# Loading order of the low-rank factors, and gates carried as columns of the dispatched rows, in a one-core attention and mixture-of-experts layer

## The chip, the cores and the metric

One core of one Trainium2 chip runs the whole program. The metric is device time in microseconds of one execution, as the median of several runs; lower is better.

## What is computed

One transformer layer on x of shape (2, 1024, 512), in float32. First attention, whose four linear maps carry a low-rank update, then a normalisation; then a top-1 mixture of eight experts with a capacity of 256 tokens each, beside a shared feed-forward network, then a normalisation again.

```python
def lora_linear(x, W, b, Bm, Am):
    return x @ W.T + b + 0.5 * (x @ Bm.T) @ Am.T      # Bm: 16 x 512, Am: 512 x 16
q, k, v = (split(lora_linear(x, ...)) for each of q, k, v)          # 16 heads of 32
out = softmax(q @ k.T * SCALE) @ v
x = layernorm(x + lora_linear(join(out), Wo, bo, Bo, Ao))

probs = softmax(xt @ Wg); eidx = argmax(probs); gate = max(probs)
pos = position of the token among those of its expert; keep = pos < 256
flat = where(keep, eidx * 256 + pos, dropped)
xd = zeros(8 * 256, 512); xd[flat] = xt                            # dispatched rows
oe = (silu(xd_e @ W1_e) * (xd_e @ W3_e)) @ W2_e                    # for each expert e
out = oe[flat] * gate * keep + (silu(xt @ sw1) * (xt @ sw3)) @ sw2
x = layernorm(x + out)
```

## The kernel before, in words

Each engine has its own program, written out by hand, and semaphores tie the programs together. A float32 product is made of three TensorE products: both operands are split into a high part (written by ScalarE) and the rest (written by VectorE), and high times high, high times low and low times high are summed. So each operand passes TensorE or a DMA, then ScalarE, then VectorE, before a product can read it.

**The opening.** The 2048 tokens are 16 tiles of 128. A string, `FIRST_ORDER` (line 132), gives the order of the work on the first eight tiles, and every engine walks the same string and does its own part of each letter. `A` is one low-rank factor A: four transposes on TensorE (line 847), a scaled copy on ScalarE (L1283) and the rest on VectorE (L1570), which raises the count `a_lo`. `B` is one factor B: ScalarE (L1290), then VectorE (L1578, `b_lo`); TensorE has no part in it. `x` is one tile of x: four transposes (L836), ScalarE (L1277), VectorE (L1555, `x_lo`). `W` is a quarter of a weight matrix: four transposes (L868) and one product of B with A added in the same bank (L870), then ScalarE (L1300) and VectorE (L1590, `w_lo`). `V` is one tile of v: twelve products (L895), then VectorE adds the bias (L1600) and GpSimd stores it (L713). The matrices come in the order v, k, q, o (`W_ORDER`). The waits that matter: `W` of matrix n waits for `a_lo` and `b_lo` of n + 1 factors (lines 854 and 855); `V` of tile t waits for `x_lo` of t + 1 tiles (line 886); the transposes of the factors wait for `a_wide`, which VectorE raises after it has waited for the loads of all four A factors (lines 1560 to 1563).

The loads: ScalarE's queue issues the four A factors and the five copies of v's B (lines 1307 to 1310). SyncE's queue issues x tile 0, v's weights in two halves, x tile 1, k's weights, the fifteen copies of the other B factors, two bias columns, x tiles 2 and 3, the bias row of v, and so on (lines 446 to 460).

After the opening come the projections of q and k, 16 halves of attention (TensorE without a pause), the output projection, the normalisation, and the routing: a chain of small VectorE operations (lines 1826 to 1865), in which the gate is the reciprocal of the summed exponentials (L1845).

**The gates.** GpSimd scatters the rows of 16 tiles to `xd_d` in DRAM (L794), then the 16 columns of gates to `gate_d` (L800). SyncE loads the gates back as one tile of 128 x 16 (L678). The experts run after half of the shared network. In expert e, ScalarE takes the result of expert e - 1 out of the banks and scales it by its gates in the same instruction, with an address out of a register (`take_oe`, L1503), and, after step 3 of 6, takes the transposed rows of expert e + 1 (`slots_hi`, L1468). SyncE loads those rows (`load_slots`, L666) once TensorE has transposed the rows that the buffer held (`xd_t`).

Of the kernel before, what the change touches and what calls it, by code (L numbers as in the profile page):

```python
# [23 lines left out]
F32 = mybir.dt.float32  # L24
# [7 lines left out]
P = 128  # L32
# [13 lines left out]
E = 8  # L46
CAP = T // E
F = 704
# [83 lines left out]
FIRST_ORDER = "AAAAB xx WWWW B V x WW V x WW B V x WW V x WW V x B V x V V".replace(" ", "")  # L132
# [110 lines left out]
def emit(nc, ctx, x, W, bias, bo, Bm, Am, Wg, W1, W3, W2, sw1, sw3, sw2, out):  # L243
# [16 lines left out]
    xd_d = nc.dram_tensor("xd_d", [E * CAP, D], F32).ap()  # L260
    gate_d = nc.dram_tensor("gate_d", [E * CAP, 1], F32).ap()
# [56 lines left out]
    rows_a = early("rows_a", [P, NT // 2, D], F32)  # L318
    freed = early.at
    at = [[early(f"at{i}{s}", [P, DC, P], FR) for s in ("hi", "lo")] for i in range(4)]  # L320
    wo = [early(f"wo{s}", [P, DC, D], FR) for s in ("hi", "lo")]
    xr = [early(f"xr{i}", [P, D], F32) for i in range(4)]
    early_end = early.at
    bo_bc = early("bo_bc", [P, D], F32)
# [3 lines left out]
    ln_v, ln_s, ln_r, ln_t, ln_scale, ln_shift = (early(f"ln_{n}", [P, NT], F32) for n in ("v", "s", "r", "t", "scale", "shift"))  # L328
    mid = Arena(nc, small_at - V_BYTES, overlay)
    raw2 = [mid(f"raw2_{i}", [P, D], F32) for i in range(2)]  # L330
    r3 = {n: mid(f"r3_{n}", [P, NT, E], F32) for n in ("lg", "d", "ex", "c", "oh", "s0", "s1", "io")}
    r2 = {n: mid(f"r2_{n}", [P, NT], F32) for n in ("mx", "sm", "gate", "em", "ps", "keep", "flat", "t")}
# [7 lines left out]
    gate_sb = mid("gate_sb", [P, E * CAP // P], F32)  # L340
    wide = Arena(nc, overlay, sum_at)
    rows_b = wide("rows_b", [P, NT // 2, D], F32)
    w13 = [[wide(f"w13_{c}{s}", [P, 2, DC, P], FR) for s in ("hi", "lo")] for c in range(2)]
    late = Arena(nc, sum_at, nc.sbuf_usable_end)
    raw13 = [late(f"raw13_{i}", [P, 2, DC, P], F32) for i in range(2)]
    w13 += [[late(f"w13_{c}{s}", [P, 2, DC, P], FR) for s in ("hi", "lo")] for c in (2, 3)]
    xdi = [late(f"xdi{i}", [P, D], F32) for i in range(2)]
# [10 lines left out]
    last_hid = xdi[0][:].bitcast(FR)  # L358
# [12 lines left out]
    def rows(t):  # L371

        return (rows_a if t < NT // 2 else rows_b)[:, t % (NT // 2)]

    def a_bank(n):

        return bank[(7, 6, 3, 2)[n]]
# [34 lines left out]
    def _(sp):  # L412
# [5 lines left out]
        def load_b(m):  # L418

            for r in range(0, RSTACK, RANK):  # L420
                sp.dma_start(lora_b[r:r + RANK, m], Bm[m]).then_inc(sem("b_ld"), 16)
# [23 lines left out]

        load_x(0, 1)
        load_w(0)
        load_x(1, 2)
        load_w(1)
        for m in W_ORDER[1:]:  # L450
            load_b(m)
# [3 lines left out]
        load_x(2, 4)  # L455
        sp.dma_start(bv_bc[:], bias[2].rearrange("(o d) -> o d", o=1).to_broadcast([P, D])).then_inc(sem("bv_ld"), 16)
# [103 lines left out]
        def clear(i):  # L560

            if i == 0:
                sp.wait_ge(sem("zeros"), 1)
                sp.dma_start(gate_d.rearrange("(p n) o -> p (n o)", p=P), zeros[:, 0:E * CAP // P]).then_inc(sem("gate_zero"), 16)
            n = E * CAP // P // len(ZERO_HALVES)
            sp.dma_start(xd_d.rearrange("(p n) (a b) -> p (n a) b", p=P, a=8)[:, i * n * 8:(i + 1) * n * 8, :],
                         zeros[:].unsqueeze(1).to_broadcast([P, n * 8, D // 8])).then_inc(sem("xd_zero"), 16)
# [91 lines left out]
        def load_slots(e):  # L659

            for j in range(2):
                r = value(e * CAP + j * P)
                if not (isinstance(e, int) and e == 0):
                    turned = value(e * 2 + (j - 1))
                    sp.wait_ge(sem("xd_t"), turned)
                sp.dma_start(xdi[j][:], xd_d[bass.ds(r, P), :]).then_inc(sem(f"xd_ld{j}"), 16)  # L666
# [6 lines left out]
        for i in range(4):  # L673
# [27 lines left out]
    def _(po):  # L701
# [89 lines left out]
        po.wait_ge(sem("xd_zero"), 16 * len(ZERO_HALVES))  # L791
# [1203 lines left out]
```

## Time and profile before

| | us |
|---|---|
| Median of 3 runs (lowest to highest) | 1065.14 (1064.82 to 1065.73) |
| The profiled execution, its time | 1065.65 |
| Its span in the profile | 1064.0 |
| TensorE busy | 1031.2 (97%) |
| VectorE busy | 727.8 (68%) |
| ScalarE busy | 551.6 (52%) |
| GpSimd busy | 544.8 (51%) |

The span runs from the first to the last instruction that the profiler saw; the execution's time lies 1.65 us above it. Busy time is the union of an engine's instructions; PE is TensorE's matmul, PEld its load of weights, DVE VectorE, ACT ScalarE, POOL GpSimd, SP SyncE; a q behind a name is that engine's sequencer, which issues DMAs. An engine that is busy 97% of the time is not at its peak for all of it. "Idle before" names the instruction that released the engine.

### The profile page before, as it was taken

To read this page: it belongs to the slowest core of one execution; us is meant where nothing else is said; L and a number is where in the kernel's file an instruction comes from. 1 tells how busy PE (TensorE), PEld (TensorE's weight loads), DVE (VectorE), ACT (ScalarE), POOL (GpSimd) and SP (SyncE) were. 2 spreads that over 40 slices of the span, in tenths; PEclk is the share of its full clock that TensorE was granted. 3 is DMA by queue.
4 is the path that set the end of the run, shared out by engine and by line. 5 is a ranking of instruction groups with operands and counts; after the bars stand their busy time and mean duration, and the time that the engine had idled before them with its cause. 6 is when DMAs were issued, how large, how long until landed. Compare 5 with 4: busy or idle time off the path is not lost.

```text
span 1064.0 us, 16137 instructions
## 1 busy us (share of the span) xinstructions
PE 1031.2 (97%) x5570; PEld 722.1 (68%) x5570; DVE 727.8 (68%) x1206; ACT 551.6 (52%) x970; POOL 544.8 (51%) x309
## 2 busy tenths in 40 slices
PE   6999999999999999999999998999999999999996
PEld 5877546465554555555446566788899999998884
DVE  4549877878788788887888459633566666664164
ACT  3311565656666565665665652522465565663116
POOL 2200788998888988888988852173000000004500
PEclk9999999999999999999999999999999999999998
DMA  8944431534327252331443465272367777765604
GB/s 269 323 124 146 119 91 50 128 82 127 92 53 180 54 134 58 80 100 51 96 161 101 140 192 165 69 233 57 98 204 228 227 215 226 229 202 121 98 1 158
DMA packets 162181, 145.74 MB, mean 137 GB/s; under 512 B 42481, under 2 KB 125681, under 8 KB 161856
## 3 DMA queue, kind: packets, MB, share of 16 engines
q1 hardware_dynamic: 154720, 128.62, 43.4%
q0 software_dynamic: 6656, 15.93, 5.4%
q8 instruction: 39, 0.64, 0.2%
q10 hardware_dynamic: 736, 0.30, 0.1%
q14 instruction: 30, 0.25, 0.1%
HBM read 84.70 MB, written 35.67 MB: 113 GB/s over the span
## 4 chain that ended last, share of the span: by engine, by line
PE 79%; DVE 9%; ACT 4%; DMA 3%; issue 3%; SPq 1%; ACTq 0%; DVEq 0%
PE bank L829 15%; PE bank L987 13%; PE bank L1000 12%; PE bank L935 11%; PE bank L923 8%; PE bank L1135 8%; PE bank L895 3%; PE bank L1045 3%; PE bank L1012 3%; DMA raw<-in_L_ffn_W_dram 3%; DVE w2lo L1778 1%; DVE mx L1637 1%; DVE sa L1785 1%; PE bank L836 1%; DVE xTlo L1555 1%
## 5 line engine op out<-in xcount | busy, mean ns | idle before, releaser
L1368 ACT ACTIVATE prob<-bank 128x512 f32<-128x512 f32 x512 | 289.8, 597 | 188.3 <-PE bank L987 179.2
L1637 DVE TENSOR_REDUCE mx<-bank 128x1 f32<-128x512 f32 x512 | 325.2, 680 | 75.8 <-PE bank L935 72.8
L758 POOL TENSOR_TENSOR psum<-psum,prob 128x1024 f32<-128x1024 f32 x156 | 366.7, 2385 | 0.0
L987 PE MATMUL bank<-Qs,Ks 97*128 97x512 f32 x512 | 208.6, 423 | 0.9 <-DMA Qs<-mrow 0.9
L935 PE MATMUL bank<-Ks,Qs 96*128 96x512 f32 x512 | 184.6, 405 | 3.5 <-DMA Qs<-plane_qhi 1.5
L987 PEld LDWEIGHTS bank<-Qs,Ks 97*128 97x128 f32 x512 | 94.2, 188 | 106.3 <-ACT prob L1368 74.3
L1000 PE MATMUL bank<-prob,V 128*32 128x512 f32 x1024 | 131.4, 602 | 0.0
L935 PEld LDWEIGHTS bank<-Ks,Qs 96*128 96x128 f32 x512 | 96.9, 189 | 49.6 <-DVE mx L1637 21.8
L808 POOL DMA_DIRECT2D oe_d<-oe_sb x16 | 8.7, 545 | 231.3 <-ACT oe_sb L1503 230.2
L758 POOL TENSOR_TENSOR psum<-prob,prob 128x1024 f32<-128x1024 f32 x32 | 76.1, 2398 | 62.9 <-ACT prob L1368 33.8
L923 PE MATMUL bank<-xThi,Wsl 128*128 128x512 f32 x256 | 98.4, 396 | 0.8 <-DVE plane_klo L1627 0.8
L1785 DVE TENSOR_TENSOR sa<-bank,sa 128x256 f32<-128x256 f32 (+1 forms) x72 | 36.8, 511 | 68.3 <-ACT sa L1445 67.8
L1445 ACT ACTIVATE sa<-bank 128x256 f32<-128x256 f32 (+1 forms) x72 | 32.4, 450 | 96.5 <-PE bank L829 93.7
L1695 DVE RECIPROCAL bank<-bank 128x128 f32<-128x128 f32 x64 | 60.6, 953 | 8.6 <-PE bank L1012 8.5
L923 PEld LDWEIGHTS bank<-xThi,Wsl 128*128 128x128 f32 x256 | 48.3, 189 | 11.2 <-issue 1.0
L1000 PEld LDWEIGHTS bank<-prob,V 128*32 128x32 f32 x1024 | 22.8, 108 | 44.9 <-issue 32.6
L713 POOL DMA_DIRECT2D v_d<-v_sb x16 | 8.9, 556 | 83.3 <-DVE v_sb L1600 83.3
L923 PE MATMUL bank<-xTlo,Wsl 128*128 128x512 f32 x128 | 50.5, 394 | 0.0
L1778 DVE TENSOR_TENSOR w2lo<-raw,w2hi 128x512 fp32r<-128x512 f32 (+1 forms) x60 | 41.1, 686 | 0.8
L1449 ACT ACTIVATE hid0hi<-sa 128x256 fp32r<-128x256 f32 (+1 forms) x36 | 17.6, 490 | 45.8 <-DVE sa L1785 45.8
L1135 PE MATMUL bank<-w2hi,hid0hi 128*128 128x512 f32 x96 | 39.2, 408 | 1.6 <-ACT oe_sb L1503 1.0
L1449 ACT ACTIVATE hid1hi<-sa 128x256 fp32r<-128x256 f32 (+3 forms) x35 | 17.0, 485 | 42.4 <-DVE sa L1785 42.4
(257 smaller groups left out, 2078.4 us busy)
## 6 DMA issues: line engine op xcount, KB each, us to landing
raw<-in_L_ffn_W_dram SPq DMA_DIRECT2D x120, 256.0 KB, 3.5
Ks<-plane_khi SPq DMA_DIRECT2D x64, 128.0 KB, 2.6
Qs<-plane_qhi SPq DMA_DIRECT2D x64, 128.0 KB, 2.3
raw<-in_L_ffn_sw_dram SPq DMA_DIRECT2D x30, 256.0 KB, 3.7
xin<-in_L_attn_x_dram SPq DMA_DIRECT2D x16, 256.0 KB, 6.0
v_d<-v_sb POOLq DMA_DIRECT2D x16, 256.0 KB, 3.7
Ks<-plane_klo SPq DMA_DIRECT2D x32, 128.0 KB, 2.5
Qs<-plane_qlo SPq DMA_DIRECT2D x32, 128.0 KB, 2.3
```

The source lines that it names most:

```text
L758: po.tensor_tensor(psum[:, pr], (prob[0] if kc == 1 else psum)[:, pr], prob[kc % RING][:, pr], ALU.add).then_inc(sem("sum_done"), 1)
L829: mm = nc.tensor.matmul(dst, lhs(a, dc), rhs(b, dc), start=dc == 0 and k == 0, stop=dc == DC - 1 and k == 2)
L923: mm = nc.tensor.matmul(pj, Wsl[:, m, a, dc, :], xT[p][:, dc, cols], start=dc == 0 and k == 0, stop=dc == DC - 1 and k == 2)
L935: mm = nc.tensor.matmul(dst, Qs[b][0:96, hh, q0:q0 + P], Ks[b][0:96, hh, part * 512:part * 512 + 512], start=True, stop=True)
L987: nc.tensor.matmul(score_at(v, i), Ks[v.b][0:97, hh, kc * P:(kc + 1) * P], Qs[v.b][0:97, hh, v.hf * HALF:(v.hf + 1) * HALF], start=True, s ...
L1000: mm = nc.tensor.matmul(ov[hh * HD:(hh + 1) * HD, :], V[b][:, kc % KC, hh * HD:(hh + 1) * HD], prob[kc % RING][:, hh, :], start=kc == 0, s ...
L1135: mm = nc.tensor.matmul(bank[4 + i], lhs[:, i * P:(i + 1) * P], w2[p][:, c, :], start=c == 0 and k == 0, stop=c == FC - 1 and k == len(pro ...
L1368: ACTV(prob[kc % RING][:, hh, :], score_at(v, i), ACT.Exp, scale=SCALE).then_inc(sem("exp_done"), 1)
L1637: ins = RED(mx[(hf + ahead) % 2][:, 4 * hh + qt, part:part + 1], src, AX.X, ALU.max)
L1695: nc.vector.reciprocal(part, part).then_inc(sem("rden"), 1)
L1778: TT(w2[1][p0:P, c], raw2[c % 2][p0:P, :], f32(w2[0][p0:P, c]), ALU.subtract).then_inc(sem("conv2"), 1)
L1785: TT(sa[r][p0:P, 0:width], gated[p0:P, 0:width], sa[r][p0:P, 0:width], ALU.mult).then_inc(sem("h_done"), 1)
```

## The change

In the opening, the A factor of v is the first load on SyncE's queue and has a count of its own; A and B of k are the only loads that stay on ScalarE's queue; B of v goes to SyncE's queue behind v's weights, the bias row of v behind it, then x tile 1, A of q and o, k's weights, x tiles 2 and 3, and then B of q and o and the bias columns. `FIRST_ORDER` changes: only the first A and B and x tile 0 stand before the four W of v; the other three A stand behind V tile 0, and every later x stands one place later against the V's. The banks and waits of the factors are fitted to this.

In the second part, a row of the rows' buffers and of `xd_d` is 514 elements in place of 512. VectorE writes the reciprocal into both extra columns (two instructions), the scatter of the rows carries them, and the scatter of the gates, its zeroing and its load fall away. When ScalarE takes the transposed rows of an expert, it first copies the gates of these 128 rows out of column 512 into one of four columns of `gate_sb`; `take_oe` reads a fixed column. The rows' buffer is free for the next load only after that copy, so `load_slots` waits for `xd_hi` (ScalarE) in place of `xd_t` (TensorE). The layout of the buffers around the rows moves.

```diff
+ROW = D + 2
-FIRST_ORDER = "AAAAB xx WWWW B V x WW V x WW B V x WW V x WW V x B V x V V".replace(" ", "")
+FIRST_ORDER = "AB x WWWW V AAA x B WW V x WW V B x WW V x WW V x B V x V x V".replace(" ", "")
-    xd_d = nc.dram_tensor("xd_d", [E * CAP, D], F32).ap()
-    gate_d = nc.dram_tensor("gate_d", [E * CAP, 1], F32).ap()
+    xd_d = nc.dram_tensor("xd_d", [E * CAP, ROW], F32).ap()
...
-        return bank[(7, 6, 3, 2)[n]]
+        return bank[(7, 7, 3, 2)[n]]
...
+        first = W_ORDER[0]
+        sp.dma_start(lora_c[:, first], Am[first].rearrange("(p c) r -> p c r", c=DC)).then_inc(sem("lora_first"), 16)
         load_x(0, 1)
         load_w(0)
+        load_b(first)
+        sp.dma_start(bv_bc[:], bias[2].rearrange("(o d) -> o d", o=1).to_broadcast([P, D])).then_inc(sem("bv_ld"), 16)
         load_x(1, 2)
+        for m in W_ORDER[2:]:
+            sp.dma_start(lora_c[:, m], Am[m].rearrange("(p c) r -> p c r", c=DC)).then_inc(sem("lora_ld"), 16)
         load_w(1)
-        for m in W_ORDER[1:]:
+        load_x(2, 4)
+        for m in W_ORDER[2:]:
             load_b(m)
         for m in (1, 0):
             sp.dma_start(bcol[:, m:m + 1],
                          bias[m][0:P].rearrange("(p o) -> p o", o=1)).then_inc(sem("qk"[m] + "_ld"), 16)
-        load_x(2, 4)
-        sp.dma_start(bv_bc[:], bias[2].rearrange("(o d) -> o d", o=1).to_broadcast([P, D])).then_inc(sem("bv_ld"), 16)
         load_x(4, 6)
...
                 if not (isinstance(e, int) and e == 0):
                     turned = value(e * 2 + (j - 1))
-                    sp.wait_ge(sem("xd_t"), turned)
+                    sp.wait_ge(sem("xd_hi"), turned)
-        sp.wait_ge(sem("gate_put"), 16 * NT)
-        sp.dma_start(gate_sb[:], gate_d.rearrange("(n p) o -> p (n o)", p=P),
-                     allow_slow_non_contiguous=True).then_inc(sem("gate_ld"), 16)
...
-                                  in_=rows(t), in_offset=None, bounds_check=E * CAP - 1,
+                                  in_=rows_gate(t), in_offset=None, bounds_check=E * CAP - 1,
-        po.wait_ge(sem("gate_zero"), 16)
-        for t in range(NT):
-            po.indirect_dma_start(out=gate_d, ...
...
+        def a_factor(n):
             pe.wait_ge(sem("a_wide"), n + 1)
+            if n > 1:
+                pe.wait_ge(sem("w_lo"), DC)
...
-                elif k >= 2:
-                    pe.wait_ge(sem("a_lo"), 4)
...
-        for m in W_ORDER:
-            ac.dma_start(lora_c[:, m], Am[m].rearrange("(p c) r -> p c r", c=DC)).then_inc(sem("lora_ld"), 16)
+        second = W_ORDER[1]
+        ac.dma_start(lora_c[:, second], Am[second].rearrange("(p c) r -> p c r", c=DC)).then_inc(sem("lora_second"), 16)
         for r in range(0, RSTACK, RANK):
-            ac.dma_start(lora_b[r:r + RANK, W_ORDER[0]], Bm[W_ORDER[0]]).then_inc(sem("b_ld_first"), 16)
+            ac.dma_start(lora_b[r:r + RANK, second], Bm[second]).then_inc(sem("b_ld_second"), 16)
...
                 ac.wait_ge(sem("xd_t"), e * 2 + (j + 1))
+                ACTV(gate_sb[:, 2 * k + j:2 * k + j + 1], xdi[j][:, D:D + 1], ACT.Copy)
...
-        def take_oe(after):
+        def take_oe(after, k):
...
-                     scale=gate_sb[:, bass.ds(after * 2 - 2 + i, 1)]).then_inc(sem("oe_rdy"), 1)
+                     scale=gate_sb[:, 2 * k + i:2 * k + i + 1]).then_inc(sem("oe_rdy"), 1)
...
-        ac.wait_ge(sem("gate_ld"), 16)
...
+        widen(0)
...
             elif w == "V":
                 if t == 0:
+                    for m in (1, 2, 3):
+                        widen(m)
                     ve.wait_ge(sem("bv_ld"), 16)
...
-        link(nc.vector.reciprocal(r2["gate"][:], r2["sm"][:]))
+        for i, part in enumerate((rows_a, rows_b)):
+            total = r2["sm"][:, i * (NT // 2):(i + 1) * (NT // 2)].unsqueeze(2).to_broadcast([P, NT // 2, ROW - D])
+            link(nc.vector.reciprocal(part[:, :, D:ROW], total))
```

`widen(n)` is the copy of factor A number n into its wide form (L1562 of before), now with a wait for that factor's load alone; q and o share one count.

## Rows read from the trace of the kernel before

**Rows 1.** The page's chain that ended last, shares of the span by engine.
```profile
PE 79%; DVE 9%; ACT 4%; DMA 3%; issue 3%; SPq 1%; ACTq 0%; DVEq 0%
```

**Rows 2.** Busy time by stretch; first stretch and length, then engines, PEclk, DMA, GB/s.
```profile
0.00:9.54 9.54, 0.00 (x0) 0.03 (x1) 0.41 (x3) 1.49 (x2) 5.67 (x10) 1.00 0.82 255
...
18.04:48.00 29.96, 29.96 (x160) 24.98 (x159) 17.93 (x27) 10.63 (x19) 8.73 (x23) 1.00 0.98 324
```

**Rows 3.** Waits of the first 30 us: us in total, times, longest.
```profile
DVE lora_a L1562 <- DMA lora_c<-in_L_attn_Ao_dram: 9.1, 1, 9.1
```

**Rows 4.** Timeline of TensorE in the opening: start, us, what, [idle before <-releaser].
```profile
9.54 3.61 PE L847 MATMUL bank<-ident,lora_a 128*80 128x128 f32 x16 [9.54 <-DVE lora_a L1562]
...
15.31 0.63 PE L868 MATMUL bank<-ident,w_raw 128*128 128x128 f32 x4 [0.85 <-DVE as__98 L1570]
...
18.04 0.39 PE L895 MATMUL bank<-wvhi,xThi 128*128 128x512 f32 x1
...
20.85 0.60 PE L836 MATMUL bank<-ident,xin 128*128 128x128 f32 x4
21.28 0.60 PE L868 MATMUL bank<-ident,w_raw 128*128 128x128 f32 x4
...
22.63 0.39 PE L895 MATMUL bank<-wvhi,xThi 128*128 128x512 f32 x1
```

**Rows 5.** The chain in order of time, the piece behind V tile 7.
```profile
48.58 2.81 PE bank L923 x12
```

**Rows 6.** Timeline of ScalarE in the opening.
```profile
13.68 0.62 ACT L1290 ACTIVATE bs<-lora_b 80x512 fp32r<-80x512 f32 x1
...
21.48 0.60 ACT L1277 ACTIVATE xThi<-bank 128x512 fp32r<-128x512 f32 x1 [2.13 <-PE bank L836]
```

**Rows 7.** Timeline of VectorE in the opening.
```profile
14.53 0.68 DVE L1578 TENSOR_TENSOR bs<-lora_b,bs 16x512 fp32r<-16x512 f32 x1
...
22.11 0.69 DVE L1555 TENSOR_TENSOR xTlo<-bank,xThi 128x512 fp32r<-128x512 f32 x1 [0.30 <-ACT xThi L1277]
22.79 0.69 DVE L1590 TENSOR_TENSOR w_stage0lo<-bank,w_stage0hi 128x512 fp32r<-128x512 f32 x1
```

**Rows 8.** DMA issues, one at a time: queue, count, KB each, us to landing.
```profile
lora_c<-in_L_attn_Av_dram ACTq DMA_DIRECT2D x1, 32.0 KB, 2.9
...
w_raw<-in_L_attn_Wv_dram SPq DMA_DIRECT2D x1, 512.0 KB, 8.2
...
lora_b<-in_L_attn_Bv_dram ACTq DMA_DIRECT2D x1, 32.0 KB, 7.0
```

**Rows 9.** Timeline of SyncE's queue: the issue of the second half of v's weights.
```profile
1.85 0.51 SPq L431 DMA_DIRECT2D w_raw<-in_L_attn_Wv_dram  x1
```

**Rows 10.** SyncE's queue up to 5.4 us, then to 10.05 us: packets, MB, share.
```profile
q1 hardware_dynamic: 830, 0.95, 58.7%
...
q1 hardware_dynamic: 1697, 2.30, 71.7%
```

**Rows 11.** Transposes of x, first 60 us: ns shortest/median/longest, first and last start.
```profile
L836 PE MATMUL bank<-ident,xin x48: 270/272/421, 12.9 to 56.7; 128*128 128x128 f32 x48
```

**Rows 12.** Timeline of TensorE between the normalisation and the logits.
```profile
658.76 0.84 PE L836 MATMUL bank<-ident,rows_b 128*128 128x128 f32 x4 [2.64 <-DVE xTlo L1555]
```

**Rows 13.** Busy time by stretch, behind rows 12 (columns as in rows 2).
```profile
660.00:664.00 4.00, 3.69 (x16) 2.78 (x14) 3.77 (x13) 1.38 (x4) 0.00 (x0) 0.69 0.00 0
```

**Rows 14.** Timeline of VectorE in the routing chain.
```profile
681.91 0.07 DVE L1848 MEMSET r_s<- 128x8 f32 x1 [0.25 <-PE bank L1182]
```

**Rows 15.** Timeline of SyncE's queue: the load of the gates.
```profile
751.20 0.43 SPq L678 DMA_DIRECT2D gate_sb<-gate_d  x1
```

**Rows 16.** Busy time by stretch, one expert (columns as in rows 2).
```profile
820.00:844.60 24.60, 24.60 (x176) 22.91 (x176) 16.70 (x27) 15.45 (x30) 1.22 (x3) 1.00 0.75 227
```

**Rows 17.** Waits of TensorE, 760 to 970 us.
```profile
PE bank L1135 <- ACT oe_sb L1503: 1.0, 4, 0.3
```

**Rows 18.** Timeline of ScalarE: a small operation.
```profile
659.14 0.21 ACT L1396 ACTIVATE ln_s<-ln_v 128x4 f32<-128x4 f32 x1 [2.28 <-DVE ln_v L1735]
```

More of the change, by code:

```diff
@@ L317, in emit @@
     early = Arena(nc, region, small_at - V_BYTES)
-    rows_a = early("rows_a", [P, NT // 2, D], F32)
+    rows_a = early("rows_a", [P, NT // 2, ROW], F32)
     freed = early.at
[L320 to L324, printed above, removed]
+    at = [[early(f"at{i}hi", [P, DC, P], FR)] for i in range(4)]
+    for i in range(3):
+        at[i].append(early(f"at{i}lo", [P, DC, P], FR))
     wg_raw = early("wg_raw", [P, DC, E], F32)
@@ L328, in emit @@
     ln_v, ln_s, ln_r, ln_t, ln_scale, ln_shift = (early(f"ln_{n}", [P, NT], F32) for n in ("v", "s", "r", "t", "scale", "shift"))
+    early.at = region + 2 * HG * L * 4
+    wo = [early(f"wo{s}", [P, DC, D], FR) for s in ("hi", "lo")]
+    xr = [early(f"xr{i}", [P, D], F32) for i in range(4)]
+    at[3].append(early("at3lo", [P, DC, P], FR))
+    early_end = early.at
+    bo_bc = early("bo_bc", [P, D], F32)
     mid = Arena(nc, small_at - V_BYTES, overlay)
@@ L339, in emit @@
     ln2_v, ln2_s, ln2_r, ln2_t, ln2_scale, ln2_shift = (mid(f"ln2_{n}", [P, NT], F32) for n in ("v", "s", "r", "t", "scale", "shift"))
-    gate_sb = mid("gate_sb", [P, E * CAP // P], F32)
-    wide = Arena(nc, overlay, sum_at)
-    rows_b = wide("rows_b", [P, NT // 2, D], F32)
+    gate_sb = mid("gate_sb", [P, 4], F32)
+    wide = Arena(nc, overlay, sum_at + 4 * NT // 2 * (ROW - D))
+    rows_b = wide("rows_b", [P, NT // 2, ROW], F32)
     w13 = [[wide(f"w13_{c}{s}", [P, 2, DC, P], FR) for s in ("hi", "lo")] for c in range(2)]
-    late = Arena(nc, sum_at, nc.sbuf_usable_end)
+    late = Arena(nc, wide.at, nc.sbuf_usable_end)
     raw13 = [late(f"raw13_{i}", [P, 2, DC, P], F32) for i in range(2)]
     w13 += [[late(f"w13_{c}{s}", [P, 2, DC, P], FR) for s in ("hi", "lo")] for c in (2, 3)]
-    xdi = [late(f"xdi{i}", [P, D], F32) for i in range(2)]
+    xdi_pair = late("xdi", [P, 2, ROW], F32)
+    xdi = [xdi_pair[:, i] for i in range(2)]
     late_at = late.at
@@ L563, in clear @@
                 sp.wait_ge(sem("zeros"), 1)
[L564 to L567, printed above, removed]
+            width = D // 8
+            total = E * CAP // P * ROW // width
+            n = total // len(ZERO_HALVES)
+            flat = xd_d.rearrange("(p n) d -> p (n d)", p=P)
+            sp.dma_start(flat[:, i * n * width:(i + 1) * n * width].rearrange("p (a b) -> p a b", b=width),
+                         zeros[:].unsqueeze(1).to_broadcast([P, n, width])).then_inc(sem("xd_zero"), 16)
+            if i == 0:
+                rest = flat[:, n * len(ZERO_HALVES) * width:]
+                sp.dma_start(rest, zeros[:, 0:rest.shape[1]]).then_inc(sem("xd_zero"), 16)
         def load_wo():
@@ L843, in _ @@
         pe.wait_ge(sem("const"), 2)
-        for n in range(4):
+        def a_factor(n):
             pe.wait_ge(sem("a_wide"), n + 1)
+            if n > 1:
+                pe.wait_ge(sem("w_lo"), DC)
             for c in range(DC):
@@ L1455, in steps @@
                 if c == 0 and between is not None:
-                    take_oe(between)
+                    take_oe(*between)
                 if c == turned_after and slots is not None:
@@ L1503, in take_oe @@
                 ACTV(oe_sb[i][:], bank[4 + i], ACT.Copy,
-                     scale=gate_sb[:, bass.ds(after * 2 - 2 + i, 1)]).then_inc(sem("oe_rdy"), 1)
+                     scale=gate_sb[:, 2 * k + i:2 * k + i + 1]).then_inc(sem("oe_rdy"), 1)
         def expert(e, k, first=False, last=False):
-            steps(e * FC + 2 * FC, CAP, (e + 1, e * FC + FC), (e + 2, e * FC + 2 * FC), between=None if first else e,
+            steps(e * FC + 2 * FC, CAP, (e + 1, e * FC + FC), (e + 2, e * FC + 2 * FC), between=None if first else (e, 1 - k),
                   slots=None if last else (e + 1, 1 - k, bank[6:8]))
         steps(FC, 512, None, (1, FC), turned_after=FC - 1, slots=(0, 0, bank[0:2]))
-        ac.wait_ge(sem("gate_ld"), 16)
         expert(0, 0, first=True)
@@ L1518, in _ @@
         expert(E - 1, 1, last=True)
-        steps((E + 2) * FC, 512, (E + 1, (E + 1) * FC), None, between=E)
+        steps((E + 2) * FC, 512, (E + 1, (E + 1) * FC), None, between=(E, 1))
         def normalised(start, stop):
```

37 lines of the change are left out of this document (20 added, 17 removed).

## The prediction

> **What bounds the kernel now.** I read the page's chain first: nearly four fifths of the span lie on TensorE [rows 1]. So the change matters where TensorE stands still or would begin to, and the busy time by stretch says where to look: it does nothing for the first 9.54 us and then, from 18.04 to 48, is busy for all of 29.96 us [rows 2]. The waits name what held the start: VectorE waited 9.1 us for the last of the four A factors [rows 3]. In TensorE's timeline the reader sees the four factors take 3.61 us, an idle 0.85 us ahead of the first W at 15.31, V tile 0 at 18.04, x tile 2 at 20.85, two W at 21.28 and V tile 1 at 22.63 [rows 4]; the chain has V tile 7 end at 48.58 [rows 5]. That second wait is worth a look: it is put down to the A factors, but a W needs B too, and VectorE finished B at 14.53 + 0.68 = 15.21, just 0.1 ahead of the W [rows 4, 7]. The first W hangs on **B**, not on A alone.
>
> Two prices come from this stretch. A W starts 15.31 - 13.68 = 1.63 us after ScalarE takes up B [rows 4, 6]. An x tile that TensorE starts to transpose at 20.85 is taken by ScalarE at 21.48 and by VectorE from 22.11 to 22.80 [rows 4, 6, 7]; with the same 0.1 us to reach TensorE, V of a tile can start **2.05 us after its x**. Before the change nobody feels this, as x of tile t + 1 is transposed ahead of V of tile t: 2.8 us of products lie between.
>
> **The change, part by part. First the start.** A of v goes out first; the same load on the other queue took 2.9 us [rows 8], so its transposes can start near 4.2 and x tile 0 follows. But the first W needs B of v, whose five copies now stand on SyncE's queue behind A, x tile 0 and both halves of v's weights, 1.34 MB. The nearest row is the second half of those weights: issued at 1.85, landed 8.2 us later, at 10.05 [rows 8, 9]. The queue moved 2.30 - 0.95 = 1.35 MB between 5.4 and 10.05 us, 0.29 MB per us [rows 10]; the 0.16 MB of B add 0.55 us. I take 10.6. Bounds: its 1.50 MB cannot have passed before 5.4 + 0.55 / 0.29 = 7.3; and the last copy, the ninth load at about 0.5 us an issue [rows 9] and so issued near 5.0, took 7.0 us in the old place [rows 8], which gives 12.0. With 0.1 to wake ScalarE, the first W starts at 10.6 + 0.1 + 1.63 = 12.3 in place of 15.31, so A and x tile 0 are early for nothing.
>
> The Trainium skill, DMA: Bandwidth & Descriptors, section Queues, rings and completion order, says that each DMA engine takes turns between the queues that have work, and takes one queue's descriptors in their order; so B loses its turn beside the weights and stands behind them. With the page's 358 GB/s the 1.5 MB would be in at about 6.3 us, an estimate, and the sum would be near +6 in place of +10.5; that the old second half of the weights landed at 10.05 speaks against the figure.
>
> Next the clock. The granted clock stands at 1.00, the 2.4 GHz level, in all of this stretch [rows 2], but a transpose of x took up to 421 ns from 12.9 on and 272 at the median [rows 11], and the four factors' took 3.61 / 4 = 0.90 us each [rows 4] where a later four take 21.28 - 20.85 = 0.43. So TensorE's first work, from 9.54 past 12.9, ran at half speed, and hid it behind factors. Later a row shows the same after idleness: 2.64 us of waiting at 658.76 [rows 12], then a granted clock of 0.69 on average [rows 13]. In the new order TensorE pauses from about 6 to 12.3, so the W start slow again. Four W take 18.04 - 15.31 = 2.73 us at full speed; I charge 2.0 us more (bounds 0 and 2.73). V tile 0 starts at 12.3 + 2.73 + 2.0 = 17.0 and ends 2.81 us later (20.85 - 18.04), at 19.8.
>
> On this the Trainium skill, TensorE: Matmul & The Clock Gate, Part 1, says that the throttled state is the default and that activity lifts it. By the granted clock of rows 2 alone the W would cost nothing extra and the sum would be 2 us less.
>
> **Second, the three A behind V tile 0.** They now cost TensorE 3 x 0.43 = 1.3 us, and x tile 1 0.43, so it is through at 21.5. But the next W, of k, needs k's B, and B stands behind three A and an x on ScalarE and VectorE. From V's end at 19.8: 0.63 us until ScalarE has the first A (21.48 - 20.85), 0.63 more until VectorE has it (22.11 - 21.48), five VectorE steps (A, A, A, x, B) at 22.79 - 22.11 = 0.68, and 0.1: 24.6. **TensorE idles for 3.1 us** where before B was done under V tile 0. Loads are not late here: k's weights, due at 24.6, are still issued early, and SyncE has no wait among these issues. V tile 1 starts two W later (22.63 - 21.28 = 1.35), at 25.95.
>
> **Third, every x stands one place later.** Now V of tile t follows its own x. For tiles 2 and 4 two W lie between: 0.43 + 1.35 = 1.78 of the 2.05 us are covered, 0.27 are lost each. Tile 3 has B of q between, which VectorE takes behind the bias of V tile 2 and ahead of x: V's result reaches VectorE 0.27 us after its end (about as here), then bias, B and x at 0.68 each and 0.1, 2.43 in all, so 0.65 lost. Tiles 5, 6 and 7 have nothing between: 2.05 - 0.43 = 1.62 lost each. In all 0.27 x 2 + 0.65 + 1.62 x 3 = **6.05 us**. From V tile 1 to the end of tile 7 it took 48.58 - 22.63 = 25.95 us [rows 4, 5], without a pause; now 25.95 + 0.43 (x tile 2, which lay ahead before) + 6.05. The end is 25.95 + 32.4 = 58.4 against 48.58: **+9.8 us**.
>
> What follows is the projections, paced by TensorE and by stacks that wait on them, and then attention. Each piece waits for the one ahead of it; I find no wait that would swallow the shift. The bias row, the other factors and the later x tiles are issued ahead of their need, and on GpSimd only the stores of v move.
>
> **Fourth, the gates.** Gone are 16 scatters of gates on GpSimd and their load; that load was issued at 751.20 [rows 15], ahead of the first expert, and held nobody, so I give no gain. Added: a second reciprocal in the routing chain. The old one ends 0.25 us before the next step is released [rows 14]; the second costs about that, so +0.1. The rows grow by 8 bytes of 2048; scatter and loads have tens of us, so 0. SyncE's new wait for ScalarE holds the loads of an expert's last weights, which are queued behind it, by two ScalarE operations; they are needed a step later, 0. The scatter's end comes no later. In an expert TensorE is busy for 24.60 of 24.60 us [rows 16] and waited 1.0 us in all for ScalarE's taking of results [rows 17]. Two copies per expert are added to ScalarE; a small operation takes 0.21 us [rows 18]. If ScalarE paces the loop, 7 experts x 2 x 0.21 = +2.9; if the fixed address ends the wait, -1.0. I take +0.6, nearer the row of a TensorE without idle time.
>
> The sum is +9.8 + 0.1 + 0.6 = **+10.5 us**. Against the profiled execution's 1065.65 that is 1076.15; it lies 0.5 above the median of the runs, 1065.14, so for the median I say **1075.6**.
>
> **The rivals.** *B lands early.* If B is in by 7.3 us the first W starts at 9.0, 3.3 us sooner; if its pause also leaves the clock up, 2.0 more. That gives +5.2 to +7.2, 1070.3 to 1072.3. For it: less stands in the queues, since k's weights go out 4 us later. Against: the landing at 10.05. Chance 0.17 for +3 to +8.
>
> *The clock falls a second time.* The 3.1 us of idle time ahead of k's W is longer than the 2.64 of rows 12, behind which the clock was at 0.69. Then two W and the start of V run at half speed, +2.0, and pauses of 1.62 us at tiles 5 to 7 may add as much: 1077.6 to 1080. Against: the 2.64 had a shorter pause just before it. Chance 0.12.
>
> *Faster.* ScalarE's register-addressed scaling is what paces the experts, and a fixed address shortens each by 1.5 us: 8 x 1.5 = 12, so 1065.14 + 9.9 - 12 = 1063.0. It decides from 1.5 us on per expert, where it beats the opening's loss by more than 0.2%. For it: TensorE waits for just this instruction. Against: 1.0 us in all, and no idle time to take. Chance 0.05.
>
> *No net change.* The opening's delay does not reach the end, because the stretch behind it waits for something else, and the earlier first W gives nothing: 1065 to 1067. For it: VectorE, not TensorE, holds the start of attention. Against: VectorE's work there waits for the same projections. Chance 0.04.
>
> **How the numbers follow.** The forecast, +8 to +12.5, has the remaining 0.62. The range takes in the early landing from +4.9 and the second fall of the clock up to +14: 1070.0 to 1079.1. Left out are the last two rivals and the ends of the others, some 0.18. About 0.2%, 2.1 us, is what a measurement of this kernel can tell from no change. Faster 0.05, same 0.04, slower 0.91.
>
> **What would show it.** Right: the factor's transposes near 4 to 5 us, an idle TensorE until about 12, released by B on VectorE; 3 us idle ahead of k's first W, released by B again; pauses of about 1.6 us ahead of V 5, 6 and 7, released by the x tiles' rest; V tile 7 ending near 58; experts at 24.6 to 25 us. Wrong: a first W before 10, V's without pauses, or an expert below 24.3 us.

## The result and the profile after

| | before | after |
|---|---|---|
| Median of the runs, us (lowest to highest) | 1064.40 (1063.71 to 1065.73, 8 runs) | 1079.04 (1074.20 to 1080.23, 7 runs) |
| The profiled execution, its time | 1065.65 | 1077.68 |
| Its span | 1064.0 | 1076.1 |
| TensorE busy | 1031.2 | 1035.1 |

The changed kernel is slower: ratio 1.0128, interval 1.0112 to 1.0145. The forecast was 1075.6 in a range of 1070.0 to 1079.1; the median lies 3.4 us above the forecast and 0.06 us below the range's upper end, and three of the seven runs lie above the range. The two profiled executions differ by 12.0 us. The other executions of the changed kernel are spread over 6 us and have no trace here, so what follows explains the 12.0 first.

In the page's chain by engine, which answers to [rows 1], TensorE's share has risen from 79% to 87%. The share doesn't say where the time was lost:

```profile
PE 87%; DVE 7%; issue 2%; ACT 2%; DMA 1%; SPq 0%; POOL 0%; ACTq 0%; DVEq 0%; POOLq 0%
```

The chain in order of time, around V tile 7 [rows 5]:

```profile
55.92 0.45 PE bank L847 x4
56.37 0.02 issue
56.40 0.60 ACT xThi L1293
57.00 0.02 issue
57.03 0.70 DVE xTlo L1571
57.73 0.04 issue
57.77 3.07 PE bank L908 x12
60.84 2.81 PE bank L939 x12
```

This piece is the loss in small: an x tile is transposed, ScalarE takes its high half, VectorE its low half, and only then may V start. Tile 7 ends at 60.84 where it ended at 48.58 before: 12.26 us, as much as the whole difference of the two spans (12.1). Behind it the two profiles take about the same time, 1015.3 and 1015.4 us. That doesn't mean that nothing was added there: run 1 finds some 2 us that the gates cost behind V tile 7, and this execution is a short one, 1.4 us under the median of the changed kernel.

TensorE's timeline of the opening [rows 4] shows where the 12.26 us arise:

```profile
6.82 1.05 PE L862 MATMUL bank<-ident,lora_a 128*80 128x128 f32 x4 [6.82 <-DVE lora_a L1581]
7.66 1.06 PE L847 MATMUL bank<-ident,xin 128*128 128x128 f32 x4
11.66 1.09 PE L881 MATMUL bank<-ident,w_raw 128*128 128x128 f32 x4 [2.94 <-issue]
...
16.81 0.63 PE L908 MATMUL bank<-wvhi,xThi 128*128 128x512 f32 x1
...
19.90 1.47 PE L862 MATMUL bank<-ident,lora_a 128*80 128x128 f32 x12
21.21 0.60 PE L847 MATMUL bank<-ident,xin 128*128 128x128 f32 x4
24.60 1.09 PE L881 MATMUL bank<-ident,w_raw 128*128 128x128 f32 x4 [2.79 <-issue]
...
35.13 0.60 PE L847 MATMUL bank<-ident,xin 128*128 128x128 f32 x4
36.84 0.63 PE L881 MATMUL bank<-ident,w_raw 128*128 128x128 f32 x4 [1.10 <-issue]
...
47.94 0.50 PE L908 MATMUL bank<-wvhi,xThi 128*128 128x512 f32 x1 [1.41 <-DVE xTlo L1571]
```

Four things are to be seen. The first W starts at 11.66 in place of 15.31, after idleness. The four W take 16.81 - 11.66 = 5.15 us, where they took 2.73. Ahead of k's first W TensorE is idle for 2.79 us, and ahead of q's first W (36.84) for 1.10. And V tiles 5, 6 and 7 are each preceded by 1.41 us of idleness. Added up against the kernel before, V tile 0 ends 0.95 us earlier, the way from there to V tile 1 takes 5.5 us longer, V tiles 1 to 4 with what stands between them 2.2, and tiles 5 to 7 with their x 5.5. The view blames "issue" for the W's; who is late is read on VectorE, in its timeline [rows 7]:

```profile
3.03 3.65 DVE L1581 COPY lora_a<-lora_c 128x192 f32<-128x192 f32 x1 [3.03 <-POOL lora_a L731]
...
10.87 0.68 DVE L1597 TENSOR_TENSOR bs<-lora_b,bs 16x512 fp32r<-16x512 f32 x1 [1.66 <-ACT bs L1306]
...
23.82 0.68 DVE L1597 TENSOR_TENSOR bs<-lora_b,bs 16x512 fp32r<-16x512 f32 x1
...
36.06 0.68 DVE L1597 TENSOR_TENSOR bs<-lora_b,bs 16x512 fp32r<-16x512 f32 x1
```

The low halves of the three B factors end at 11.55, 24.50 and 36.74, each 0.10 to 0.11 us ahead of the W that stood idle. All three W's hang on B. Busy time by stretch (columns as in [rows 2]) shows the clock:

```profile
11.66:16.81 5.15, 5.15 (x21) 4.51 (x22) 2.41 (x4) 1.79 (x3) 0.00 (x0) 1.00 1.02 311
24.60:27.19 2.59, 2.59 (x10) 2.32 (x11) 0.41 (x1) 0.60 (x1) 0.00 (x0) 0.50 0.00 0
```

In the second row the granted clock is 0.50, the 1.2 GHz level, and two W take 2.59 us instead of 1.35: the clock fell in the 2.79 us of idleness ahead of them. In the first row the column still says 1.00, yet the W run at the same half rate; there only the durations tell it, as in the kernel before, whose first transposes took up to 421 ns [rows 11].

In the routing chain the second reciprocal is there, and the step behind it starts without waiting [rows 14]; in VectorE's timeline:

```profile
693.57 0.25 DVE L1869 RECIPROCAL rows_a<-r_sm 128x16 f32<-128x16 f32 x1
693.86 0.25 DVE L1869 RECIPROCAL rows_b<-r_sm 128x16 f32<-128x16 f32 x1
694.18 0.07 DVE L1872 MEMSET r_s<- 128x8 f32 x1
```

### The profile page after: what moved, and what is told of

It reads as the page before. It is cut to its first block, busy times and chain, and to the rows that moved or that the text cites. A ratio compares the mean times of both kernels' runs of the same rounds, so it can differ in the third digit from the quotient of the medians.

```text
span 1076.1 us, 16114 instructions
## 1 busy us (share of the span) xinstructions
PE 1035.1 (96%) x5570; PEld 724.1 (67%) x5570; DVE 731.2 (68%) x1207; ACT 553.1 (51%) x986; POOL 528.4 (49%) x293
## 4 chain that ended last, share of the span: by engine, by line
PE 87%; DVE 7%; issue 2%; ACT 2%; DMA 1%; SPq 0%; POOL 0%; ACTq 0%; DVEq 0%; POOLq 0%
PE bank L840 20%; PE bank L1003 13%; PE bank L1016 12%; PE bank L951 11%; PE bank L1151 10%; PE bank L939 8%; PE bank L908 3%; PE bank L1061 3%; PE bank L1028 3%; DVE mx L1659 1%; PE bank L847 1%; DVE xTlo L1571 1%; PE bank L881 1%; DMA raw<-in_L_ffn_W_dram 1%; DVE st L1750 1%
```

## The experiments

All ratios are against the kernel before, measured on the same chip; "V tile 7" is its end by the chain in order of time (48.58 us before, 60.84 after).

| run | median, us | ratio (interval) | V tile 7, us |
|---|---|---|---|
| gates only | 1066.92 | 1.0019 (1.0005 to 1.0034) | 47.88 |
| opening only | 1075.06 | 1.0108 (1.0085 to 1.0131) | 58.15 |
| x ahead | 1071.80 | 1.0069 (1.0047 to 1.0091) | 52.19 |
| k's B early | 1074.48 | 1.0092 (1.0071 to 1.0113) | 56.76 |
| v's B on ScalarE's queue | 1075.73 | 1.0113 (1.0085 to 1.0141) | 56.67 |
| the same, K cleared later | 1076.34 | 1.0109 (1.0078 to 1.0141) | 60.73 |
| all of the opening | 1065.92 | 1.0013 (1.0001 to 1.0024) | 49.16 |
| the same, warmed | 1064.67 | 1.0004 (0.9990 to 1.0018) | 46.24 |
| opening only, mended and warmed | 1063.28 | 0.9986 (0.9975 to 0.9997) | 45.69 |
| places only | 1064.87 | 1.0006 (0.9995 to 1.0018) | 48.54 |
| weights at 64 bytes | 1078.26 | 1.0124 (1.0098 to 1.0149) | 62.18 |

**1. The two halves of the change.** Each half was put on the kernel before by itself; the diffs are the two halves of the one shown above, split between the opening (loads, factors, order) and the gates (rows of 514 columns, their tiles, scatter and scaling). In the opening's half alone three of the counts share a semaphore with a later one, as there are too few.

> The kernel before with the second half of the change alone: the gates as two more columns of the dispatched rows, their own copy, scatter and load gone, every load and the order of the opening as before. Theory (the whole loss lies in the opening's order): 0 to +0.7 us against the kernel before, V tile 7 ends at 48.6 us as before, and the expert stretch and the routing chain come out as in the changed kernel. Rival (the gate part carries a share of the loss, hidden behind the opening's shift): +2 us or more, with a wait that the kernel before does not have between 640 and 1000 us.

> The kernel before with the first half of the change alone: the loads, the factors' separate counts and the new order of the opening; gates by their own scatter and load as before. Theory: +12 to +15 us against the kernel before, the same as the whole change within 1 us, V tile 7 ends at 60.7 us. Rival (the gate part carries a share, or the two parts trouble each other): at least 2 us away from the whole change.

The opening alone costs 1.08%, the gates 0.19%; the sum, 1.27%, is the change's 1.28%. So the opening carries some five sixths of the loss, but the theory's bound for the gates, +0.7, is exceeded: +2.0 us (0.5 to 3.6). V tile 7 came 0.7 us earlier than in the kernel before in the profiled execution, so those 2 us lie behind it. The profiles point the same way: from the first projection behind V tile 7 to the last matmul it takes 1002.6 to 1004.7 us, 1003.8 on average, in the four of this study without gates in the rows, and 1004.5 to 1007.3, 1005.7 on average, in the nine with them. These averages mix in something else, though: from 655 to 680 us the granted clock is 0.93 in seven of the nine and in two of the four, and 1.00 in the others. So the price rests on the medians of this run; in run 5 the same opening with and without the gates in the rows differs by 1.4 us in the medians, with intervals that overlap. The greater part of the profiles' difference sits in the looped experts; run 6 looks for it.

In the opening alone TensorE again stood idle for 2.8 us ahead of k's first W, but the two W and the V tile behind it ran at full rate, which saves 1.5 us (1.2 and 0.2). V tile 0 ended 1.2 us earlier too, 0.4 of it by an earlier first W. So V tile 7 ends 2.7 us earlier than in the changed kernel.

**2. x ahead of V.** Every x tile from 2 on stands ahead of the V tile before its own, and q's B ahead of V tile 2:

```diff
-"AB x WWWW V AAA x B WW V x WW V B x WW V x WW V x B V x V x V"
+"AB x WWWW V AAA x B WW x V WW x B V WW x V WW x V x B V x V V"
```

> The changed kernel with one edit: from V tile 2 on every x tile is transposed ahead of the V tile before it instead of right ahead of its own, so that its high and low half are taken off PSUM while a V tile runs (q's B moves with it, to the place ahead of V tile 2). Theory: each V that waits on VectorE's low half of its own x loses that wait: 1.41 us at V tiles 5, 6 and 7, about 0.3 at V tiles 2 and 4, 1.1 at q's first W and about 0.3 at V tile 3, in all 6 to 7 us; V tile 7 ends at 54 us, 5.5 us above the kernel before. Rival (the x tiles' or W's transfers land late, and the order of transposes only shows it): less than 2 us gained, and the idle time moves to a wait on a DMA.

V tile 7 ends at 52.19, 8.65 us earlier. 1.5 of it are the clock, which stayed up here behind the idle 2.79 us. From k's first W to V tile 7 it takes 52.19 - 24.39 = 27.8 us; the opening alone, whose clock stayed up too, needs 58.15 - 23.39 = 34.8. The order, with q's B moved along, is worth 7.0 us in the opening. TensorE's timeline, with no idle time ahead of q's first W (33.58):

```profile
24.39 0.63 PE L881 MATMUL bank<-ident,w_raw 128*128 128x128 f32 x4 [2.79 <-issue]
...
29.00 0.60 PE L881 MATMUL bank<-ident,w_raw 128*128 128x128 f32 x4
...
33.58 0.60 PE L881 MATMUL bank<-ident,w_raw 128*128 128x128 f32 x4
```

The wait list has no wait for xTlo left up to V tile 7, and no wait for a DMA took its place, so the rival of late transfers falls.

**3. k's B ahead of V tile 0.**

```diff
-"AB x WWWW V AAA x B WW V ..."
+"AB x WWWW B V AAA x WW V ..."
```

> The changed kernel with one edit: k's B factor is widened ahead of V tile 0, instead of behind the three A's and x tile 1. Theory: k's first W no longer waits for VectorE's low half of B and starts at 21.6 to 22.0 us instead of 24.60 (2.6 to 3.0 us gained); and because PE no longer stands idle there, the granted clock of the two W's stays at full speed (another 1.3 us): V tile 7 ends 3.9 to 4.3 us earlier, at 56.5. Rival a (the clock falls for another reason): 2.6 to 3.0 us gained only, with a granted clock of 0.50 in the W's as before. Rival b (k's B or W has not landed by then): under 1 us, and the first W waits for a DMA.

k's first W starts at 21.35, a little ahead of the 21.6 expected, and the two W run at full rate. V tile 7 ends 4.08 us earlier, inside the theory's 3.9 to 4.3, but with luck: 0.56 of it is not the edit's, as V tile 0 had ended at 19.34 in place of 19.90. The remaining 3.5 fall short of the theory, which left out a new wait of V tile 1 for the low half of its x:

```profile
21.35 0.66 PE L881 MATMUL bank<-ident,w_raw 128*128 128x128 f32 x4
...
23.28 0.50 PE L908 MATMUL bank<-wvhi,xThi 128*128 128x512 f32 x1 [0.36 <-DVE xTlo L1571]
```

Whether the clock falls is not settled by the idle time alone. Of the six profiles with 2.8 us idle ahead of k's W, it fell in three (the changed kernel, K cleared later, weights at 64 bytes) and stayed in three (opening only, x ahead, v's B on ScalarE's queue); where the idle time was gone it fell in none. Nor did it fall behind 2.62 us of idleness at 671.05 in the changed kernel, where the granted clock is 1.00 from 672.3 to 676.3, though it had fallen there before [rows 12, 13]. What decides between the two is open. The price varies too. In the changed kernel the fall cost 1.24 us at the two W and 0.24 at V tile 1; in the kernels with K cleared later and with weights at 64 bytes the clock stayed down for most of V tile 1, which took 4.4 us in place of 2.8. This is V tile 1 with K cleared later (columns as in [rows 2]):

```profile
25.70:30.10 4.40, 4.40 (x13) 3.42 (x12) 0.98 (x2) 0.60 (x1) 1.06 (x4) 0.60 0.79 231
```

So the fall costs 1.5 to 2.9 us and can be part of the spread between runs; the runs without a trace don't show it.

**4. When the first W can start.** v's B is issued first on ScalarE's queue, k's B takes its place on SyncE's; in the second kernel GpSimd also waits for VectorE's copy before it clears the row of K.

```diff
-        load_b(first)
+        load_b(second)
...
+        for r in range(0, RSTACK, RANK):
+            ac.dma_start(lora_b[r:r + RANK, W_ORDER[0]], Bm[W_ORDER[0]]).then_inc(sem("b_ld_first"), 16)
...
-        po.wait_ge(sem("as_zero"), 1)
+        po.wait_ge(sem("a_wide"), 1)
         po.memset(f32(Ks[0][96:97, :, :]), 1.0).then_inc(sem("ks_ones"), 1)
```

> The changed kernel with two loads exchanged between queues: v's B factor is issued first thing on ScalarE's queue (1.0 to 3.4 us) and k's B in v's old place on SyncE's (2.9 to 5.3 us), behind v's weights. Theory (the first W waits for v's B, which on SyncE's queue is issued 1.9 us later and lands behind 1 MB of weights): B is there by 7, the first W then waits for VectorE's low half of A (9.22 in the changed kernel) and of B after it, and starts at 10.0 us instead of 11.66; the whole kernel gains 1.5 to 2 us against the changed kernel. Rival (the first half of v's weights, not B, sets the start): first W stays at 11 us or later and the idle time there ends on the weights.

> As the kernel with v's B on ScalarE's queue, and GpSimd clears the row of K only once VectorE has widened v's A. Theory (the widening copy took 3.65 us instead of 0.25 because GpSimd's clearing of K ran beside it): the copy takes 0.2 to 0.3 us, PE's first transposes start at 3.6 to 4.2 us instead of 6.82, v's A is ready by 7, and the first W starts at 8.2 to 8.8 us, bound by B's landing and its two halves: 1.2 to 1.8 us earlier than without this edit, about 3 us ahead of the changed kernel. Rival a (the copy is slow because it is the engine's first, or waits for v's A): it still takes over 3 us. Rival b (v's weights land later than B): the first W stays near 10 us.

The first W started at 10.04 in the first kernel, as expected: ScalarE took B up at 8.40, behind A, and the start was bound by A's low half and B's right behind it. The kernel's time, 1.13% above the kernel before, is not told apart from the changed kernel's 1.28%. In the second, VectorE's copy took 0.26 us in place of 3.65, so the cause of the slow copy is shown. VectorE's timeline, then GpSimd's:

```profile
3.03 0.26 DVE L1581 COPY lora_a<-lora_c 128x192 f32<-128x192 f32 x1 [3.03 <-POOL lora_a L731]
5.94 0.69 DVE L1589 SCALAR_TENSOR_TENSOR as__98<-bank,as__98 16x512 fp32r<-16x512 f32 x1 [2.65 <-ACT as__98 L1299]
```

```profile
3.35 3.51 POOL L733 MEMSET Ks<- 1x4096 f32 x1 [0.35 <-DVE lora_a L1581]
```

But the first W came at 10.44, not at 8.2 to 8.8, so that price was wrong: B itself was now late, as ScalarE's timeline shows.

```profile
9.00 0.63 ACT L1306 ACTIVATE bs<-lora_b 80x512 fp32r<-80x512 f32 x1 [3.09 <-DMA lora_b<-in_L_attn_Bv_dram]
```

From the end of the last of B's five issues to its use it took 10.21 - 5.27 = 4.9 us in the changed kernel, behind the weights on one queue, and 9.00 - 3.40 = 5.6 alone on the other: B's place behind 1 MB of weights cost the last copy, for which ScalarE waits, nothing that shows. The place did cost the copies ahead of it: the median of the five landed 5.4 us after its issue behind the weights and 3.5 alone. What moving B bought is its earlier issue. That V tile 7 went back to 60.73 in the second kernel, 4.1 us behind the first, is mostly the fall of the clock shown in run 3 (2.9 us).

**5. All of it, and the clock.** The opening's edits together, and then 20 transposes of the identity into a bank that the first W overwrites, between x tile 0 and that W.

```diff
-"AB x WWWW V AAA x B WW V x WW V B x WW V x WW V x B V x V x V"
+"AB x WWWW B x V AAA WW x V WW x B V WW x V WW x V x B V x V V"
```

```diff
+                if k == 0:
+                    for _ in range(20):
+                        nc.tensor.transpose(bank[4][:, 0:P], ident[:], ident[:])
                 weights(k // DC, k % DC, k % DC + 1)
```

> The changed kernel with the edits on the opening taken together: v's B on ScalarE's queue, K cleared behind the widening, every x tile one place ahead of the V tile that needs its bank's turn, k's and q's B ahead of the V tile before their W's. Theory (the loss is made of these waits and nothing else in the opening): first W at 8.2 to 8.8 us, no wait of PE for VectorE's low half of x or of B from there on, V tile 7 ends at 43 to 46 us (48.6 in the kernel before, 60.7 in the changed one), and the kernel comes to 1060 to 1064 us where the kernel before has 1065: 2 to 5 us faster than it. Rival (the earlier start only uncovers the transfers: k's and q's weights and the x tiles come from the same queue): PE waits for DMA on k's weights or x, and V tile 7 ends at 47 us or later.

> The kernel with the opening's edits taken together, and 20 transposes of the identity into an unused PSUM bank between x tile 0 and the first W, where PE stands idle for 4.5 us; their result is not used. Theory (the first four W's and the start of V tile 0 run at half rate, 5.16 us for the four where the kernel before takes 2.73, because PE stood idle ahead of them, while in the kernel before 16 transposes of A's and two of x ran there): the four W's take 2.7 to 3.2 us, V tile 7 ends 2 to 2.5 us earlier than without the transposes, first W within 0.5 us of 10.7. Rival a (the W's are slow by something else, as the loads that run beside them): they still take 5 us, and the time does not change. Rival b (transposes do not raise the clock, only matmuls with sums do): the same as rival a, with the transposes themselves at 262 ns to the last.

> The first half of the change alone with the same edits and the 20 transposes: the opening's loads and order mended, gates by their own scatter and load as before. Theory: the mended and warmed opening ends 2 us ahead of the kernel before (V tile 7 at 46 to 47 us against 48.6) and the gate part's 2 us are not paid: 1061 to 1063 us, 2 to 4 us faster than the kernel before. Rival (the gate part costs nothing, its 2 us were chance): within 1 us of the kernel with the same opening and the gates in the rows.

Together the edits take 11.7 us of the opening back, but not more: V tile 7 ends at 49.16, not at 43 to 46, and the time is 1065.92, not 1060 to 1064. The rival's sign is right and its mechanism is not: from the first W to V tile 7 TensorE waits only 0.5 us, for VectorE's low half of A. What eats the early first W (10.68 against 15.31, 4.6 us) is mostly work that the kernel before does ahead of its first W: the three later A (1.3 us) and x tile 1 (0.9), then that 0.5, and above all four W at half rate (2.4). The stretch of the four W, without and with the transposes ahead of them:

```profile
10.68:15.84 5.16, 5.16 (x21) 4.43 (x22) 2.42 (x4) 1.79 (x3) 0.00 (x0) 1.00 1.03 323
```

```profile
10.49:13.21 2.72, 2.72 (x20) 2.44 (x21) 1.81 (x3) 1.67 (x3) 0.00 (x0) 1.00 1.05 396
```

The transposes, whose result nobody reads, begin at 422 ns each and end at 273, and the W behind them are as fast as in the kernel before; V tile 7 ends 2.9 us earlier. Both rivals fall by the W: the 262 ns that the second one names would be near the full rate of a transpose here, 273. With the old gates the mended and warmed opening is faster than both kernels, 0.14% (0.03 to 0.25%) under the kernel before. Its V tile 7 is 2.9 us earlier than there and its profiled span 3.8 us shorter; of this the medians show 1.3, less than the 2 to 4 expected.

**6. Where the gates' 2 us are.** In the experts a block of 24 matmuls of 256 columns took 2.80 us in the kernel before with every weight tile; in the changed one it takes 2.84 with w_0, w_2 and w_3 and 2.73 with w_4. The tiles moved by 64 to 96 bytes. One run has only the moved places; the other puts the weight tiles of the changed kernel at multiples of 64 bytes, for which the slot tiles move behind w_4 and w_5. The cuts are of the first run, then of the second.

```diff
-    wide = Arena(nc, overlay, sum_at)
-    rows_b = wide("rows_b", [P, NT // 2, D], F32)
+    wide = Arena(nc, overlay, sum_at + 4 * NT // 2 * (ROW - D))
+    rows_b = wide("rows_b", [P, NT // 2, ROW], F32)
...
-    xdi = [late(f"xdi{i}", [P, D], F32) for i in range(2)]
+    xdi_pair = late("xdi", [P, 2, ROW], F32)
+    xdi = [xdi_pair[:, i, 0:D] for i in range(2)]
```

```diff
-    wide = Arena(nc, overlay, sum_at + 4 * NT // 2 * (ROW - D))
+    wide = Arena(nc, overlay + 32, sum_at + 4 * NT // 2 * (ROW - D) + 32)
...
-    xdi_pair = late("xdi", [P, 2, ROW], F32)
-    xdi = [xdi_pair[:, i] for i in range(2)]
...
+    xdi_pair = late("xdi", [P, 2, ROW], F32)
+    xdi = [xdi_pair[:, i] for i in range(2)]
```

> The kernel before with the places of the tiles alone as the gate part has them: rows and slot tiles two columns wider (the columns are not used), the tiles behind them moved by 64 to 96 bytes, the attention tail's tiles in the new sequence; gates, scatters and loads as before. Theory (of the gate part's 2 us the greater share is where the experts' weights lie): blocks of 24 matmuls take 2.84 us with w_0, w_2, w_3 and 2.73 with w_4 as in the changed kernel (2.80 before), +0.1 us an expert, and the time is 0.7 to 2 us above the kernel before. Rival a (the gate's own steps cost it: two reciprocals, a copy of the gate per slot tile on ScalarE, wider scatters): blocks perhaps moved, the time within 0.4 us of the kernel before. Rival b (nothing is moved by the places): blocks at 2.80 us.

> The changed kernel with the experts' split weights w_0 to w_3 moved by 32 bytes and w_4, w_5 by some kilobytes (the pair of slot tiles lies behind them instead of ahead), so that all start at a multiple of 64 bytes; nothing else differs. In the changed kernel a block of 24 matmuls of 256 columns takes 2.84 us with w_0, w_2, w_3 and 2.73 with w_4, where all of them took 2.80 before; w_4 alone starts at a multiple of 64 there, beside w_5. Theory (the gate part's loss of 2 us is in good part the address of these tiles): the blocks of w_0, w_2, w_3 fall to 2.73 us, which is 0.11 in four blocks of each of eight experts, 3 to 4 us against the changed kernel. Rival (w_4 is fast by its place in the order, w_5 with the same address is not): blocks unchanged within 0.02 us and the time within 1 us.

Groups of matmuls in six looped experts (mean ns of one is the last figure ahead of the second bar), with the moved places alone, and with the weights at 64 bytes:

```profile
L835 PE MATMUL bank<-xThi,w_0hi 128*128 128x256 f32 x48 | 13.5, 281 | 0.0
L835 PE MATMUL bank<-xThi,w_4hi 128*128 128x256 f32 x48 | 13.3, 277 | 0.0
```

```profile
L840 PE MATMUL bank<-xThi,w_0hi 128*128 128x256 f32 x48 | 13.5, 281 | 0.0
L840 PE MATMUL bank<-xThi,w_4hi 128*128 128x256 f32 x48 | 13.5, 281 | 0.0
```

The places alone change the matmuls just as the whole change does (279 ns for all of them before), so the moved places are what changes the blocks; but the sum is +0.1 us an expert, and the run's +0.6 us (-0.5 to +1.9) does not tell itself from nothing. The multiple of 64 bytes is not the reason: with it w_4 lost its gain on average and w_0 won next to none, and the time stayed that of the changed kernel (1.24 and 1.28% above the kernel before). That theory fell. Nor does the weight tile's place settle it alone: in the same run w_4's block takes 2.73 us in the first two experts and 2.83 or 2.84 in the other six, from the same tile. These are the starts of that block and of the matmul behind it in the second expert, then in the third:

```profile
819.19 0.28 PE L840 MATMUL bank<-xThi,w_4hi 128*128 128x256 f32 x1
...
821.92 0.39 PE L1151 MATMUL bank<-w2hi,hid1hi 128*128 128x512 f32 x1
...
843.80 0.28 PE L840 MATMUL bank<-xThi,w_4hi 128*128 128x256 f32 x1
...
846.63 0.40 PE L1151 MATMUL bank<-w2hi,hid1hi 128*128 128x512 f32 x1
```

What else decides is open. Six looped experts take 145.7 to 147.2 us in the three profiles with neither gates nor moved places, 146.35 with the places alone, and 146.95 to 149.1, 147.9 on average, in the nine with gates. By these averages the greater share, some 0.26 us an expert, would come with the gate's own steps; that is not shown, as the kernel before itself, at 147.2, lies inside the range of the nine. It is not the wait for ScalarE's taking of results: that came to 0.7 us in all in the changed kernel, 1.0 before [rows 17]. Which of the steps would pay it was not tried.

## Why the prediction came out as it did

- **The place and the mechanism** were right in the main. The greater part of the loss is the opening's, TensorE's waits for the low halves of B and of x, and everything behind V tile 7 is carried along. The runs with the waits taken out one by one show it.
- **B's landing and the first W**: forecast 10.6 and 12.3, measured 10.21 and 11.66. The landing was estimated by the megabytes ahead of B on its queue; run 4 shows that for the last copy these were not the price. The first W came 0.64 us before its forecast.
- **The factor's transposes** were to start near 4 to 5 us and started at 6.82, because GpSimd's memset held up the copy ahead of them (run 4). This cost nothing here, as B came later still.
- **The half rate of the first four W**: 4.73 us were charged for them, measured 5.15, near the upper bound of 5.46, and V tile 0 took 3.09 in place of 2.81. That is 0.7 us too little, and the early first W made up for it: that V tile 0 ended at 19.90, forecast 19.8, is luck.
- **k's B behind the three A**: forecast 24.6, measured 24.60.
- **The second fall of the clock** stood among the rivals with 0.12 and was in the profiled execution: 1.24 us at the two W, 0.24 at V tile 1. That is the larger part of what the opening lost above the forecast, 12.26 - 9.8 = 2.5 us. The pauses of 1.41 us at tiles 5 to 7 cost no clock. Half of the profiles with that idle time show the fall, so by this count it belonged into the sum with about half its price.
- **The step that failed** is tile 3 in the third part. B of q was counted as it delays the x behind it, and the two W were counted as cover. But those W need that same B and stood idle for 1.10 us, so from x to V tile 3 took 3.09 us where it took 1.78 before: 1.31 lost, not 0.65. A wait that had been found at v's and k's W was not looked for at q's.
- **Tiles 5 to 7**: forecast 2.05 us from x to V, measured 2.01.
- **The gates**: +0.7 was too little. By itself that half costs 2.0 us; the bound of -1.0 to +2.9 for the experts held, the value taken was too low. Where the 2.0 us arise is shown only in part (run 6).
- **The sum** was +10.5. The profiles show +12.0, the medians +14.6, to which the two halves add up by their own runs (1.08 and 0.19%). Where an execution without a trace loses its time is not shown. The spread between executions, 6 us, was not foreseen at all, and that the median lies inside the range, by 0.06 us, is luck.

## What to carry to other kernels

An early start is worth only what the engine can then go on with: the first W came 3.65 us earlier and V tile 0 ended 0.95 us sooner (20.85 to 19.90), because the work ahead of the first W in the kernel before, four factors and two x tiles, had to be done anyway and had brought TensorE to its full rate by then. When the order of work is changed, go through every instruction for each of its operands, not for the one that was late before, and through each engine that makes them; one slot of lookahead between a tile's making and its use, with q's B moved ahead too, was worth 7 us here. Where an engine must stand idle ahead of a long stretch, filling the gap with work of no use was worth 2.4 us at four W.

## What was not expected of the hardware

A GpSimd memset of one partition, 3.51 us long, stretched a VectorE copy of 0.26 us to 3.65 us; the copy ended 0.12 us after the memset. With the memset put behind the copy, the copy took 0.26 us. The Trainium skill, SBUF — State Buffer, Who interferes with whom, says that the two engines share a port pair as a lock, which a VectorE copy may need and whose loser is blocked for the whole instruction. The trace agrees that the copy is blocked until the memset ends, though by the trace the copy began 0.02 us ahead of it; and it shows the other side too: a VectorE operation with one operand in PSUM took its usual 0.69 us while the same memset ran.

The granted clock of the first 17 us reads 1.00 in every stretch although matmuls run at half rate there; only their durations (422 ns a transpose against 273 at full rate) show it. The trace of the changed kernel has no entry for the clock ahead of 17.47 us, and the column counts a stretch without an entry as 1.00. And 256-column matmuls of the same shape took 277, 279 or 281 ns on average. Moving the tiles in SBUF was enough to change this, but the same weight tile in one place also took both 2.73 and 2.84 us for a block of 24, and no wait on record explains it.
